# The inverse Fourier step of an output stage: from eight 128-row matmuls per chunk to sixteen 64-row ones in two row groups

## The chip, the cores and the metric

The kernel runs on one core of a Trainium2 chip. A core has TensorE (PE, with its weight loads shown apart as PEld), VectorE (DVE), ScalarE (ACT), GpSimd (POOL) and SyncE (SP), which work side by side and wait for one another through semaphores. The metric is the device time of one execution in microseconds (us).

## What is computed

A hybrid block on 16 images of 96 channels and 64x64 pixels: a normalisation, a Mamba scan layer, and then a layer on 4096 tokens of 96 channels. The part that matters here is the second half of the Fourier mixing in that last layer:

```python
X = jnp.fft.fft(h, axis=1, norm='ortho')                 # h: tokens x 192 hidden channels
xr = relu(X.real * rd - X.imag * idg + rb)
xi = relu(X.imag * rd + X.real * idg + ib)
y = jnp.fft.ifft(xr + 1j * xi, axis=1, norm='ortho').real
o = jnp.einsum('bnh,ch->bnc', y, w2)                     # back to 96 channels, then a batch norm
t = t + bn(o)
t = t + ffn(layer_norm(t))                               # values rounded to an 8-bit float
```

The 4096-point inverse transform is done in two steps of 64 points. The first is in the stage before. The second is the matmul of this case: for each of the 64 columns n2 of the 64x64 token grid, a 64x64 inverse Fourier matrix is applied to 64 numbers, for 192 hidden channels.

## The kernel before

The program is a row of stages, one behind the other: group norm, the scan (the longest, about 6.6 ms), the forward Fourier step (`spectrum_in_stage`), the mixing stage, and `output_stage`, in which the change lies. Each stage is written engine by engine, with the order of every engine written out by hand and semaphores between them.

`output_stage` goes over 16 images; an image is 8 chunks of 512 tokens, so there are 128 chunks. All engines run the function `step(g, i)` once per chunk, through `chunk_steps` (16 steps for two images, a loop over the images between, 16 steps and a drain of 7 more). In one step an engine works on several chunks at different depths: `chunk_behind(g, i, lag)` is the chunk that came `lag` steps earlier. In one step TensorE does, in this order: two of three first feed-forward matmuls (`ps_f`, lag 6), the inverse Fourier step (`ps_y`, lag 0), the centring matmul (`ps_c`, lag 2), the third `ps_f`, the variance matmul (`ps_v`, lag 3), the output projection (`ps_o`, lag 1, two matmuls), and the second feed-forward matmuls (`ps_g`, lag 7, three). All are float32 but `ps_f` and `ps_g`, which are 8-bit floats. The profile leaves numbers out of names: `b_ps_y` is `b3_ps_y`, and `b_y` stands for both `ysb` and `y16`.

The data of the inverse step lie in `dd`: 128 partitions, of which rows 0 to 63 hold the 64 frequencies of an even column n2 and rows 64 to 127 those of the odd column next to it. The moving operand `fi` is a 128x128 matrix made by `np.kron(eye(2), f.T)`: two 64x64 inverse Fourier matrices on the diagonal, zeros elsewhere. A chunk has 8 columns n2, so 4 pairs, and 192 channels are two halves (`hf`) of 96: 8 matmuls with 96 columns of weights from `dd` and 128 moving columns. The result `ps_y` fills two PSUM banks, half 0 in bank 0 and half 1 in bank 1, with the columns n2 in order.

ScalarE copies bank 0 to `ysb[:, k, 0]` (the semaphore `y0`), VectorE bank 1 to `ysb[:, k, 1]` (`y1`). The projection `ps_o` waits for both, ScalarE scales it into `ob`, VectorE adds the residual into `t1` (waiting for `scaled`), and `ps_c` of the next step waits for `t1` (`summed`). GpSimd adds the layer-0 delta into `xt` for the next image in the last four steps of an image, and the final sum in every step.

Of the kernel before, what the change touches and what calls it, by code (L numbers as in the profile page):

```python
# [8 lines left out]
ACT = mybir.ActivationFunctionType  # L9

B, C, H, W = 16, 96, 64, 64
# [32 lines left out]
def stand_apart(eng, passed):  # L44


    eng.sem_inc(passed, 1)
# [1152 lines left out]
def output_stage(nc, x, delta, back, w, out):  # L1200
# [6 lines left out]
    with ExitStack() as ctx:  # L1207
# [9 lines left out]
        dd = sb("b3_dd", [128, 2, NF // 2, DI])  # L1217
# [8 lines left out]
        ysb = sb("b3_y", [C, 2, 2, TC])  # L1226
# [8 lines left out]
        fi = sb("b3_fi", [128, 128])  # L1235
# [11 lines left out]
        ps_y = pb("b3_ps_y", [C, 2, TC])  # L1247
# [10 lines left out]
        passed = sem("b3_passed")  # L1258
# [18 lines left out]
        def by_n2(tile):  # L1277
            return tile.rearrange("c (a n) -> c a n", a=NJ)

        @block.sync  # L1280
        def _(sp):
            n_w = load_consts(sp, s_w, [
                (cen[:, :], w["centre"]), (avg[:, :], w["average"]), (fi[:, :], w["idft1"]),
                (w2[:, 0, :], w["w2"][0]), (w2[:, 1, :], w["w2"][1]), (bn[:, :], w["bn2"]), (wf1[:, :], w["wf1"]),
                (wf2[:, :, :].rearrange("p a b -> p (a b)"), w["wf2"]), (bf1[:, :], w["bf1"]), (bf2[:, :], w["bf2"])])
            assert n_w == 160

            def load(g, b):
                r = g * 2 + b

                wait(sp, inversed, (r - 1) * NCH)
                for par in range(2):
                    for ri in range(2):
                        p0 = 64 * par + 32 * ri
                        sp.dma_start(dd[p0:p0 + 32, b, :, :], back[g, ri, par::2, :, b, :].rearrange("n k c -> k n c"))\
                          .then_inc(dd_in[b], 16)
                wait(sp, summed, (r - 1) * NCH)
                sp.dma_start(xt[:, b, :], xv[g, b]).then_inc(xt_in[b], 16)
                wait(sp, added, r * NCH)
                sp.dma_start(dl[:, :, :], dv[g, b]).then_inc(dl_in, 16)  # L1300

            load(0, 0)
            load(0, 1)
            with sp.Fori(1, G) as g:
                load(g, 0)
                load(g, 1)
# [42 lines left out]
        @block.scalar  # L1349
        def _(act):  # L1350
            act.wait_ge(s_w, 160)
            act.wait_ge(s_set, 1)
            nc.scalar.activation(bn[:, 3:4], bn[:, 3:4], ACT.Sqrt, bias=eps[:, :]).then_inc(s_set, 1)
            nc.scalar.preload_act_table_set("natural_log_exp_and_others")
            act.wait_ge(s_setv, 6)

            def first_layer(at, tiles):

                if at:
                    c, k, r = at  # L1360
                    for m in tiles:
                        wait(act, up, c * 3 + (m + 1))

                        wait(act, relued, c * 3 + (m - 2))
                        nc.scalar.activation(y16[:, m, :], ps_f[:, (3 * k + m) % 2, :], ACT.Copy).then_inc(up16, 1)  # L1365

            def step(g, i):
                at = chunk_behind(g, i, 3)
                if at:
                    c, k, r = at  # L1370
                    wait(act, copied, c + 1)
                    wait(act, varred, c - 1)
                    nc.scalar.activation(sq[:, k % 2, :], tn[:, k % 4, :], ACT.Square).then_inc(squared, 1)
                first_layer(chunk_behind(g, i, 6), (0, 1))
                at = chunk_behind(g, i, 0)
                if at:
                    c, k, r = at
                    wait(act, inversed, c + 1)

                    wait(act, mixed, c - 1)  # L1380
                    nc.scalar.activation(ysb[:, k % 2, 0, :], ps_y[:, 0, :], ACT.Copy).then_inc(y0, 1)
                first_layer(chunk_behind(g, i, 6), (2,))
                at = chunk_behind(g, i, 3)
                if at:
                    c, k, r = at
                    wait(act, varred, c + 1)

                    wait(act, quant, c - 3)
                    nc.scalar.activation(lv[:, k % 4, :], ps_v[:, :], ACT.Ln, bias=eps[:, :]).then_inc(logged, 1)
                at = chunk_behind(g, i, 1)  # L1390
                if at:
                    c, k, r = at
                    wait(act, mixed, c + 1)
                    wait(act, summed, c - 1)
                    nc.scalar.activation(ob[:, k % 2, :], ps_o[:, :], ACT.Identity,
                                         scale=bn[:, 0:1], bias=bn[:, 1:2]).then_inc(scaled, 1)
                at = chunk_behind(g, i, 7)
                if at:
                    c, k, r = at
                    wait(act, down, c + 1)  # L1400
                    wait(act, o_done, c)
                    nc.scalar.activation(g16[:, :], ps_g[:, :], ACT.Copy).then_inc(down16, 1)
                at = chunk_behind(g, i, 3)
                if at and at[1] % 2 == 1:
                    c, k, r = at

                    wait(act, logged, c + 1)
                    pair = lv[:, k % 4 - 1:k % 4 + 1, :]
                    nc.scalar.activation(pair, pair, ACT.Exp, scale=-0.5).then_inc(exped, 2)  # L1409

            chunk_steps(act, step, 7)

        @block.vector
        def _(dve):
# [35 lines left out]
            def step(g, i):  # L1450
                at = chunk_behind(g, i, 5)
                if at:
                    c, k, r = at
                    wait(dve, exped, c + (2 - k % 2))
                    wait(dve, copied, c + 1)

                    wait(dve, up, (c - 1) * 3)
                    stand_apart(dve, passed)
                    nc.vector.tensor_tensor(xq[:, k % 2, :], tn[:, k % 4, :], lv[:, k % 4, :], ALU.mult, saturate=False)\  # L1459
                      .then_inc(quant, 1)  # L1460
                at = chunk_behind(g, i, 0)
                if at:
                    c, k, r = at
                    wait(dve, inversed, c + 1)
                    wait(dve, mixed, c - 1)
                    nc.vector.tensor_copy(ysb[:, k % 2, 1, :], ps_y[:, 1, :]).then_inc(y1, 1)  # L1466
                cast_first_layer(chunk_behind(g, i, 6), (0, 1))
                at = chunk_behind(g, i, 2)
                if at:
                    c, k, r = at  # L1470
                    wait(dve, centred, c + 1)

                    wait(dve, quant, c - 3)
                    nc.vector.tensor_copy(tn[:, k % 4, :], ps_c[:, :]).then_inc(copied, 1)  # L1474
                cast_first_layer(chunk_behind(g, i, 6), (2,))
                at = chunk_behind(g, i, 1)
                if at:
                    c, k, r = at
                    wait(dve, scaled, c + 1)
                    if k % NCH == 0:  # L1480
                        wait(dve, added, r * NCH + NCH)

                    wait(dve, finished, c - 7)
                    nc.vector.tensor_tensor(by_n2(t1[:, k % 8, :]), of_chunk(xt[:, k // NCH, :], k % NCH),  # L1484
                                            by_n2(ob[:, k % 2, :]), ALU.add).then_inc(summed, 1)
                at = chunk_behind(g, i, 7)
                if at:
                    c, k, r = at
                    wait(dve, down16, c + 1)
                    wait(dve, finished, c - 1)  # L1490
                    nc.vector.tensor_scalar(o16[:, k % 2, :], g16[:, :], bf2[:, :], None, ALU.add).then_inc(o_done, 1)  # L1491
# [4 lines left out]
        def _(pe):  # L1496
# [3 lines left out]
            def mm(out_, lhsT, rhs, start=True, stop=True):  # L1500
                return nc.tensor.matmul(out_, lhsT, rhs, start=start, stop=stop)  # L1501
# [11 lines left out]
            def step(g, i):  # L1513
                first_layer(chunk_behind(g, i, 6), (0, 1))
                at = chunk_behind(g, i, 0)
                if at:
                    c, k, r = at
                    b, j = k // NCH, k % NCH
                    if j == 0:
                        pe.wait_ge(dd_in[b], g * 64 + 64)  # L1520

                    wait(pe, y0, c)
                    wait(pe, y1, c)
                    for hf in range(2):
                        for a in range(4):
                            ins = mm(ps_y[:, hf, a * 128:(a + 1) * 128], dd[:, b, 4 * j + a, hf * C:(hf + 1) * C],
                                     fi[:, :])
                    ins.then_inc(inversed, 1)
                at = chunk_behind(g, i, 2)
                if at:  # L1530
# [194 lines left out]
```

## Time and profile before

| | us |
|---|---|
| median of 3 runs | 9333.42 |
| the three runs | 9322.9, 9336.13, 9333.42 |
| the profiled execution | 9342.01 |
| its span, first to last instruction | 9340.3 |

The profile is of one execution. It gives each engine's busy time, groups of like instructions, waits and what ended them, and the chain of work that ended last. One float32 matmul of the program is two MATMUL records (and two LDWEIGHTS records) in the profile; this text calls each a pass. A matmul record is longer than its turn on the engine, since the records of successive matmuls overlap; the distance between starts is the turn. The granted clock (PEclk) is given as a share of 2.4 GHz; its two levels are 2.4 and 1.2 GHz.

### The profile page before, as it was taken

Reading aid. Unit: us, or ns where it says so; the run is one execution under the profiler, and the core shown is the slowest. Engines: PE = TensorE matmul, PEld = TensorE weight load, DVE = VectorE, ACT = ScalarE, POOL = GpSimd, SP = SyncE. Lnnn points to the kernel's source line nnn. Section 1 sums busy time; section 2 is a strip of 40 time slices with the busy share of each in tenths; the row PEclk is TensorE's granted clock in tenths of the full one; section 3 lists DMA queues with packets and bytes.
Section 4 is the critical chain, followed back from the end, with each engine's and each line's share of the span. In section 5 each row is a group of like instructions: output and inputs, shape, how many; then the busy total and the mean of one; then the engine's idle time right before and its main releaser. Section 6 shows DMA issues by size and latency. Waiting matters only on the chain. (4 is left out here: it accounts for less than half of the span.)

```text
span 9340.3 us, 119914 instructions
## 1 busy us (share of the span) xinstructions
PE 8565.4 (92%) x31456; PEld 3075.6 (33%) x31456; DVE 7836.0 (84%) x10019; ACT 5816.2 (62%) x9630; POOL 5548.0 (59%) x2593
## 2 busy tenths in 40 slices
PE   0999999999999999999999999999987979979998
PEld 0222222222222222222222222222223545545554
DVE  5588989888899988888889888888995757758888
ACT  0566666666666666666666666666654645546666
POOL 0467666766677666766677666766674533333333
PEclk9999999999999999999999999999978989999999
DMA  9344444444444444444444444444446875555553
GB/s 264 110 149 148 151 146 148 147 152 144 142 149 153 152 142 153 147 149 143 147 150 152 144 143 151 147 148 142 148 148 145 196 188 150 151 135 126 135 135 88
DMA packets 736741, 1391.47 MB, mean 149 GB/s; under 512 B 40929, under 2 KB 209121, under 8 KB 725698
## 3 DMA queue, kind: packets, MB, share of 16 engines
q1 hardware_dynamic: 715586, 1279.72, 45.4%
q10 hardware_dynamic: 18944, 82.78, 2.4%
q0 software_dynamic: 1792, 25.17, 0.7%
q14 instruction: 373, 3.06, 0.1%
q8 instruction: 46, 0.75, 0.0%
HBM read 1145.35 MB, written 242.16 MB: 149 GB/s over the span
## 5 line engine op out<-in xcount | busy, mean ns | idle before, releaser
L721 POOL TENSOR_TENSOR p<-h,c_t 128x1024 f32<-128x1024 f32 x1536 | 3745.5, 2443 | 2092.8 <-DVE h L681 2083.6
L681 DVE TENSOR_TENSOR_SCAN h<-da,hst,ps_x 128x512 f32<-128x512 f32 x3072 | 3753.7, 1264 | 193.4 <-ACT da L575 182.6
L575 ACT ACTIVATE da<-dtb,a_neg 128x512 f32<-128x512 f32 x3072 | 2045.0, 714 | 1046.3 <-DVE h L681 930.6
L674 DVE TENSOR_TENSOR ps_x<-ps_x,b_t 128x512 f32<-128x512 f32 x3072 | 1975.7, 689 | 422.8 <-PE ps_x L388 418.5
L388 PE MATMUL ps_x<-dtx,xsel 32*128 32x512 f32 x6144 | 1767.0, 652 | 146.9 <-DVE h L681 146.7
L388 PE MATMUL ps_pp<-xin,taps 96*128 96x512 f32 (+1 forms) x4608 | 1708.7, 609 | 39.7 <-DMA xin<-xn_chunks 39.7
L388 PEld LDWEIGHTS ps_pp<-xin,taps 96*128 96x128 f32 (+1 forms) x4608 | 559.4, 162 | 1153.5 <-issue 1067.2
L388 PEld LDWEIGHTS ps_x<-dtx,xsel 32*128 32x128 f32 x6144 | 465.9, 185 | 1399.9 <-DVE h L681 825.5
L388 PE MATMUL ps_pp<-xa,wm 128*128 128x512 f32 (+3 forms) x2048 | 748.2, 680 | 120.7 <-ACT xa L564 53.3
L388 PE MATMUL ps_y<-p,ysel 128*32 128x512 f32 x6144 | 834.7, 616 | 6.4 <-POOL p L721 6.4
L575 ACT ACT_TABLE_LOAD x441 | 565.8, 1283 | 26.1 <-DMA dtb<-dt_rows 14.2
L564 ACT ACT_TABLE_LOAD x380 | 487.5, 1283 | 117.2 <-POOL zs L721 104.1
L1195 POOL TENSOR_TENSOR b_u<-b_u,b_coef 128x384 f32<-128x384 f32 x264 | 264.1, 1000 | 478.0 <-DVE b_u L1171 478.0
L1339 POOL TENSOR_TENSOR b_out<-b_t,b_o 96x512 f32<-96x512 f32 x128 | 179.8, 1407 | 517.1 <-DVE b_o L1491 353.4
L617 ACT ACTIVATE ab<-ps_pp,cols 128x512 f32<-128x512 f32 x192 | 132.1, 688 | 559.8 <-PE ps_pp L388 559.8
L560 ACT ACTIVATE hst<-h,keepcol 128x2 f32<-128x2 f32 x1534 | 434.6, 283 | 0.0
L882 POOL TENSOR_TENSOR b_sum<-b_xt,b_dl 96x512 f32<-96x512 f32 x128 | 286.0, 2235 | 249.4 <-PE b_ps_c L975 214.1
L388 PEld LDWEIGHTS ps_pp<-xa,wm 128*128 128x128 f32 (+3 forms) x2048 | 202.3, 177 | 654.1 <-issue 354.9
L721 POOL TENSOR_TENSOR dtx<-ab,dtx 128x1536 f32<-128x1536 f32 x64 | 222.1, 3470 | 280.7 <-DVE dtx L708 280.7
L1109 ACT ACTIVATE b_q<-b_q 128x384 f32<-128x384 f32 x264 | 138.1, 523 | 369.6 <-DVE b_q L1180 369.6
L388 PE MATMUL ps_pp<-xh,cdiag 128*128 128x512 f32 x768 | 346.9, 601 | 0.0
L1171 DVE TENSOR_TENSOR b_u<-b_ps_r,b_coef 128x384 f32<-128x384 f32 x264 | 147.3, 558 | 207.9 <-PE b_ps_i L1143 207.9
(148 smaller groups left out, 11390.3 us busy)
## 6 DMA issues: line engine op xcount, KB each, us to landing
dtb<-dt_rows SPq DMA_DIRECT2D x3072, 256.0 KB
dt_rows<-dt SPq DMA_DIRECT2D x64, 768.0 KB, 3.8
b_xt<-in_x SPq DMA_DIRECT2D x32, 1536.0 KB, 12.8
b_dl<-delta_chunks SPq DMA_DIRECT2D x32, 1536.0 KB, 17.4
spectrum<-b_fa SPq DMA_DIRECT2D x128, 384.0 KB, 6.0
b_at<-spectrum SPq DMA_DIRECT2D x64, 768.0 KB, 8.9
spectrum_back<-b_dt ACTq DMA_DIRECT2D x32, 1536.0 KB, 5.1
b_dd<-spectrum_back SPq DMA_DIRECT2D x64, 768.0 KB, 13.9
```

Of the source, the lines that this page charges most:

```text
L388: return nc.tensor.matmul(out, lhsT, rhs, start=start, stop=stop)
L560: nc.scalar.mul(hst[:, 2 * sv:2 * sv + 2], h[:, sv % NH, :, TC - 1], keepcol[:, 1 - pv, :])\
L564: return nc.scalar.activation(out, in_, ACT.Silu, bias=bias)
L575: ins = nc.scalar.activation(da[:, s % 2, j, :], dtb[:, s % NDT, j, :], ACT.Exp, scale=a_neg[:, 2 * s + j:2 * s + j + 1])
L674: nc.vector.tensor_tensor(bu[:, j, :], bu[:, j, :], b_t[:, par, b, :], ALU.mult)\
L681: ins = nc.vector.tensor_tensor_scan(h[:, s % NH, j, :], da[:, s % 2, j, :], bu[:, j, :], hst[:, 2 * s + j:2 * s + j + 1], ALU.mult, ALU.add)
L721: return nc.gpsimd.tensor_tensor(out, a, b, op)
L882: nc.gpsimd.tensor_tensor(ts[:, k % 2, :].rearrange("c (a n) -> c a n", a=NJ), tokens, change, ALU.add)\
L1109: nc.scalar.activation(Q[:, m, :], Q[:, m, :], ACT.Relu)
L1171: nc.vector.tensor_tensor(U[:, m, :], ps_r[:, m, 0:N2], c1, ALU.mult).then_inc(u_done, 1)
L1195: nc.gpsimd.tensor_tensor(U[:, m, :], U[:, m, :], c3, ALU.add).then_inc(biased, 1)
L1339: nc.gpsimd.tensor_tensor(of_chunk(ot[:, :], k % NCH), by_n2(t1[:, k % 8, :]), by_n2(o16[:, k % 2, :]), ALU.add).then_inc(finished, 1)
```

## The change

Instead of one matmul on all 128 rows per pair of columns, the two 64-row blocks are multiplied apart: rows 0 to 63 (`par` 0, the even column) write bank 0, rows 64 to 127 (`par` 1, the odd column) write bank 1. So there are 16 matmuls of 64 rows, 96 weight columns and 64 moving columns. The banks no longer hold halves but parities, so that each of the two copies writes every second block of 64 of `ysb`, across both halves. A semaphore increment (`stand_apart`) is put on TensorE between the waits and the first matmul.

```diff
+        def of_half(tile, k, par):
+
+            return tile[:, k, :, :].rearrange("c h t -> c (h t)").rearrange("c (n p t) -> c p n t", p=2, t=64)[:, par]
+
...
-                    nc.scalar.activation(ysb[:, k % 2, 0, :], ps_y[:, 0, :], ACT.Copy).then_inc(y0, 1)
+                    nc.scalar.activation(of_half(ysb, k % 2, 0), ps_y[:, 0, :].rearrange("c (n t) -> c n t", t=64), ACT.Copy).then_inc(y0, 1)
...
-                    nc.vector.tensor_copy(ysb[:, k % 2, 1, :], ps_y[:, 1, :]).then_inc(y1, 1)
+                    nc.vector.tensor_copy(of_half(ysb, k % 2, 1), ps_y[:, 1, :].rearrange("c (n t) -> c n t", t=64)).then_inc(y1, 1)
...
                     wait(pe, y0, c)
                     wait(pe, y1, c)
-                    for hf in range(2):
-                        for a in range(4):
-                            ins = mm(ps_y[:, hf, a * 128:(a + 1) * 128], dd[:, b, 4 * j + a, hf * C:(hf + 1) * C],
-                                     fi[:, :])
+                    stand_apart(pe, passed)
+                    for n in range(8):
+                        hf, a = n // 4, n % 4
+                        for par in range(2):
+                            rows = slice(64 * par, 64 * par + 64)
+                            ins = mm(ps_y[:, par, 64 * n:64 * n + 64], dd[rows, b, 4 * j + a, hf * C:(hf + 1) * C],
+                                     fi[rows, rows])
                     ins.then_inc(inversed, 1)
```

TensorE's order in one step of the full pipeline, before (each row is a group of equal matmuls, with the shape that is written):

```order
L1501 MATMUL b_ps_f<-b_xq,b_wq 128x512 x2
L1501 MATMUL b_ps_y<-b_fi,b_dd 96x128 x8
L1501 MATMUL b_ps_c<-b_t,b_cen 96x512
L1501 MATMUL b_ps_f<-b_xq,b_wq 128x512
L1501 MATMUL b_ps_v<-b_sq,b_avg 96x512
L1501 MATMUL b_ps_o<-b_y,b_w 96x512 x2
L1501 MATMUL b_ps_g<-b_h,b_wq 96x512 x3
```

The same step of the changed kernel:

```order
L1505 MATMUL b_ps_f<-b_xq,b_wq 128x512 x2
L1505 MATMUL b_ps_y<-b_fi,b_dd 96x64 x16
L1505 MATMUL b_ps_c<-b_t,b_cen 96x512
L1505 MATMUL b_ps_f<-b_xq,b_wq 128x512
L1505 MATMUL b_ps_v<-b_sq,b_avg 96x512
L1505 MATMUL b_ps_o<-b_y,b_w 96x512 x2
L1505 MATMUL b_ps_g<-b_h,b_wq 96x512 x3
```

Nothing changes its place: only the group `b_ps_y` has twice as many matmuls with half as many columns each.

## Rows read from the trace of the kernel before

**Rows 1.** The page: span, and busy time of each engine.

```profile
span 9340.3 us, 119914 instructions
PE 8565.4 (92%) x31456; PEld 3075.6 (33%) x31456; DVE 7836.0 (84%) x10019; ACT 5816.2 (62%) x9630; POOL 5548.0 (59%) x2593
```

**Rows 2.** Busy time in the two halves of one image of the output stage.

```profile
core 0: us, PE busy (x) PEld busy (x) DVE busy (x) ACT busy (x) POOL busy (x), PEclk, DMA share, GB/s
8471.10:8497.60 26.50, 26.13 (x121) 14.86 (x120) 22.94 (x45) 19.98 (x35) 5.42 (x4) 1.00 1.01 245
8497.60:8528.40 30.80, 28.12 (x121) 15.47 (x120) 28.45 (x44) 20.28 (x35) 17.17 (x13) 0.94 0.21 42
```

**Rows 3.** The chain of work in one step: start, length, what.

```profile
8605.17 1.75 PE b_ps_y L1501 x16
8606.92 0.86 PE b_ps_c L1501 x2
```

**Rows 4.** Timeline of TensorE in the second half: start, length, what, idle before.

```profile
8506.24 1.16 PE L1501 MATMUL b_ps_c<-b_t,b_cen 96*96 96x512 f32 x2 [2.20 <-DVE b_t L1484]
```

**Rows 5.** Waits in 14 images, 8414.9 to 9248.2 us: total, times, longest.

```profile
PE b_ps_c L1501 <- DVE b_t L1484: 54.0, 52, 2.5
```

**Rows 6.** Durations by tile (`b_y`, `b_ps_y`): min, median and max in ns.

```profile
L1441 DVE TENSOR_SCALAR b_r<-b_y,b_bf x384: 333/348/1385, 8398.3 to 9326.0; 128x512 f16<-128x512 f16 x192
L1466 DVE COPY b_y<-b_ps_y x128: 672/680/693, 8350.1 to 9294.5; 96x512 f32<-96x512 f32 x128
L1381 ACT ACTIVATE b_y<-b_ps_y x128: 579/593/599, 8350.1 to 9294.3; 96x512 f32<-96x512 f32 x128
L1501 PEld LDWEIGHTS b_ps_y<-b_fi,b_dd x2048: 159/163/284, 8346.3 to 9293.1; 128*96 128x96 f32 x187
```

**Rows 7.** Scan stage, 64-row matmuls in two row groups: timeline of TensorE.

```profile
4009.70 0.69 PE L388 MATMUL ps_pp<-zs,wmo 64*128 64x512 f32 x1
4009.71 0.69 PE L388 MATMUL ps_y<-zs,wmo 64*128 64x512 f32 x1
4010.23 0.59 PE L388 MATMUL ps_pp<-zs,wmo 64*128 64x512 f32 x1
```

**Rows 8.** The weight loads of the same matmuls.

```profile
4009.70 0.18 PEld L388 LDWEIGHTS ps_pp<-zs,wmo 64*128 64x128 f32 x1 [0.76 <-issue]
4009.70 0.18 PEld L388 LDWEIGHTS ps_y<-zs,wmo 64*128 64x128 f32 x1
4009.81 0.19 PEld L388 LDWEIGHTS ps_pp<-zs,wmo 64*128 64x128 f32 x1
```

**Rows 9.** Groups, first scan run: matmuls in two column groups by turns.

```profile
L388 PE MATMUL ps_pp<-xin,taps 96*64 96x512 f32 x36 | 7.9, 595 | 0.0
```

**Rows 10.** Forward Fourier stage, timeline of TensorE: into, in and out of 64-row blocks.

```profile
7094.83 1.02 PE L975 MATMUL b_ps_v<-b_sq,b_avg 96*96 96x512 f32 x2
7095.79 0.88 PE L975 MATMUL b_ps_f<-b_h,b_f 64*64 64x384 f32 x8
7096.59 1.10 PE L975 MATMUL b_ps_c<-b_sum,b_cen 96*96 96x512 f32 x2
```

**Rows 11.** The weight loads there, of 64 and of 96 columns.

```profile
7095.79 0.21 PEld L975 LDWEIGHTS b_ps_f<-b_h,b_f 64*64 64x64 f32 x8 [0.79 <-issue]
7096.59 0.24 PEld L975 LDWEIGHTS b_ps_c<-b_sum,b_cen 96*96 96x96 f32 x2 [0.60 <-POOL b_sum L882]
```

**Rows 12.** Records by tile (`b_ps_f`, `b_ps_c`): min, median and max in ns.

```profile
L975 PE MATMUL b_ps_f<-b_h,b_f x1024: 482/494/533, 7091.8 to 7591.9; 64*64 64x384 f32 x171
L1501 PE MATMUL b_ps_c<-b_t,b_cen x256: 590/594/1169, 8371.5 to 9305.7; 96*96 96x512 f32 x128
```

**Rows 13.** Weight loads behind a wait that had emptied TensorE's queue.

```profile
7591.46 0.24 PEld L975 LDWEIGHTS b_ps_f<-b_h,b_f 64*64 64x64 f32 x8 [1.80 <-issue]
```

**Rows 14.** VectorE groups that write without and with a pitch.

```profile
L708 DVE TENSOR_SCALAR dtx<-ab 128x1536 f32<-128x1536 f32 x64 | 59.9, 935 | 7.8 <-ACT ab L623 7.8
L138 DVE TENSOR_SCALAR gn_padded<-gn_x,gn_gm,gn_rs 96x4096 f32<-96x4096 f32 x16 | 38.6, 2410 | 17.9 <-DMA xn_chunks<-gn_padded 17.2
```

## The prediction

> **What bounds the kernel now.** I read the page first, then the two halves of an image in windows, then the chain, the waits and the timeline of the output stage, and last, in other stages, the rows of operations that the change brings in. TensorE is the busiest engine of the whole [rows 1], but the change touches only the output stage, about 950 us of 9340, and there the bound changes within each image. In the first four steps of an image TensorE is busy for 26.13 of 26.50 us, at a granted clock of 1.00, that is at the 2.4 GHz level, while VectorE has 3.6 us to spare [rows 2]. In the last four, GpSimd's work rises from 5.42 to 17.17 us, VectorE's busy time from 22.94 to 28.45, and the steps take 30.80 us [rows 2]. There TensorE stands still: the centring matmul `ps_c` waits for VectorE's residual sum `t` (2.20 us in the step shown) [rows 4], because VectorE's rectifying adds, 348 ns in the median, go up to 1385 [rows 6]. Such waits came 52 times in 14 images, 54.0 us together, so 1.04 us each [rows 5]. Of the 112 steps of these images 60 had none, which is 69 of all 128 if the first and last image are like the others. In those 69 steps a microsecond of TensorE is worth about a microsecond; in the other 59 a shorter `ps_y` only lengthens the wait, and a longer one is covered up to about 1.04 us.
>
> **What is removed.** The chain shows the inverse step as 16 passes in 1.75 us, 0.109 us a turn, with no hole before `ps_c` [rows 3]. `ps_c` takes 0.86 us for two passes of 512 columns, 0.43 each [rows 3], so a pass costs time by its moving columns: 128 columns are 0.107. The loads of the 96 weight columns, records of 163 ns [rows 6], go on beneath the passes before them.
>
> **What comes instead.** 32 passes of 64 columns, each 64/512 of 0.43 = 0.054 us, in two row groups. One behind the other they would take 1.73 us and nothing would be won. But matmuls on 64 rows in different row groups run at the same time: two passes of 512 columns begin 0.01 us apart, and the next pair comes 0.53 us later, with the first load inside that time, where one behind the other they would need 0.86 [rows 7]. A long alternation holds this too, shown for column groups: 36 passes of 512 columns in 7.9 us, 0.22 each instead of 0.43 [rows 9]. So the passes themselves need 16 x 0.054 = 0.86 us.
>
> The weight loads need more. Every new pass has its own load of 96 columns, and these have not become shorter, since half the rows does not halve them: in the 64-row pair the second load of a group begins 0.11 us after the first, for 128 columns [rows 8]. Two 96-column loads together take 0.24 us, of which one record is 0.163, so the second begins 0.08 us after the first [rows 11]; 96/128 of 0.107 gives 0.08 as well. The loads of the two row groups begin together [rows 8], so I take them as parallel: 16 loads in each group, one every 0.08 us, with the 0.054 us passes beneath.
>
> Two borders are added. Before the 64-row block of the forward stage, the last `ps_v` record ends at 7095.85; a record of 594 ns for a turn of 430 has a tail of 0.16 [rows 3, 12], so its turn ended at 7095.69 and the first 64-row load came at 7095.79 [rows 10, 11]: 0.10 us of standstill, and then the load itself, which nothing covers. On the way out, the block's records end at 7096.67, less a tail of 482 ns minus 384/512 of 430, 0.16, so 7096.51, and the next load begins at 7096.59 [rows 10, 12]: 0.08 us, and again an uncovered load of 0.08.
>
> The sum for one chunk: 0.10 + 0.08 + 15 x 0.08 + 0.05 + 0.08 + 0.08 = 1.59 us instead of 1.75, so 0.16 us less. The halved arithmetic does not arrive, because the weight loads become the longer side.
>
> **A rule that speaks against it.** In the rows the loads run beneath a pass of the same rows: with 0.08 for a load and 0.107 for a pass, 16 one after the other would be 3.0 us, and the chain has 1.75 [rows 3]. The Trainium skill, page "TensorE: Matmul & The Clock Gate", section "Part 3: Packing small matmuls — row/col tiling", says that a load overlaps matmuls under way only where its row group is another one. By that rule, as an estimate, each group here would take load and pass in turn, and a chunk 2.40 us; by the row it takes 1.59. The trace of before does not bear the rule out for full rows, and I go by the row, but in the 64-row mode with loads longer than passes no row shows it, so it stays among the rivals.
>
> **The other edits.** The added semaphore increment stands ahead of `ps_y`; queued behind it are only TensorE's own matmuls. TensorE's sequencer runs ahead of the array, `y0` and `y1` of the chunk before were given long before, and nothing is late. If that cover is gone, it costs a share of the 0.16 us. The number of issued instructions in this step doubles. Behind a wait that had emptied the queue, eight loads, with matmuls between them, took 0.24 us, of which the last load alone is 0.13 [rows 11, 13]: 0.11 us for eight, so 0.45 for 32, hidden below 1.59. The same page, section "Part 2: What happens when you issue a matmul", has about 62 ns per matmul where the sequencer does it in its own code; 32 of these would be 1.98 us and a chunk about 2.3, by an estimate; the row is far from it. The copies write blocks of 64 with a pitch. VectorE's write into a padded tile costs 2410 ns for 4096 elements, 0.59 each, and one without a pitch 935 for 1536, 0.61 [rows 14], so 680 ns [rows 6] stays. For ScalarE no row shows a pitch; its copy is 593 ns [rows 6], and with 6.5 us idle of 26.50 [rows 2] even 0.2 us more is hidden. Both copies still start when the last matmul ends, and read one bank each. No DMA, no other matmul and no order changes.
>
> **The sum.** 69 x 0.16 = 11 us less: 9342 - 11 = 9331 for the profiled execution, whose own time is 8.6 us above the median of the runs. So against the median, 9333.4 - 11 = 9322. Its own range is 9313 (all 128 steps gain 0.16, 20 us) to 9333. A measurement of this kernel can tell about 0.2%, 18.7 us, from no change, so this case mostly reads as no change.
>
> **The rivals.**
> - *Loads and passes of one row group in turn* (0.13). A turn is 0.08 + 0.054 = 0.134, a chunk 0.10 + 16 x 0.134 + 0.16 = 2.4 us, 0.65 more than before; 69 x 0.65 = 45, so 9378, slower. For it: no row has loads longer than passes. Against it: the 36-pass alternation and the old `ps_y` both show loads beneath passes [rows 3, 9]. It decides from a turn of 0.09 us on: (1.75 - 0.39) / 15. That is only 0.01 above what I took.
> - *The two groups' loads one behind the other* (0.10). A turn of 0.16 makes 2.8 us, 1.04 more: 69 x 1.04 = 72, and the waits of the other steps are just used up, so 9405. Against it: the loads that begin together [rows 8]; for it: no row shows it under steady load.
> - *The loads stay hidden* (0.13). A turn of 0.054 makes 1.2 us, 0.55 less: 38 us, so 9295, faster. Against it: the 0.08 and 0.11 between loads [rows 8, 11].
> - *The saving turns into waiting everywhere* (0.12). In the first half `ps_c` may be ready for `t` just before VectorE delivers it, since VectorE is already busy for 22.94 of 26.50 us [rows 2]. Then nothing changes: 9333.
>
> My own case has 0.52. The range: from the rival with hidden loads, of which I hold half, 9298, to a little above the first slower one, 9395; the serial loads and the rest are left out, about 0.17. Faster by over 0.2%: 0.13 and 0.05 of my own case, 0.18. Slower by over 0.2%: 0.13 + 0.10 and 0.02 for the unknown clock: it stood at 0.94 in the half with waits [rows 2], and more standstill could lower it. Within 0.2%: 0.57.
>
> **What will show it.** In the profile after, the inverse step should be a group of 32 passes of 64*96 in about 1.4 us from first to last start, starting in pairs, with loads 0.08 us apart in each group, and a hole of about 0.1 us ahead of it and behind it. The first half of an image should fall from 26.5 us to about 25.9, the second half stay near 30.8, the waits of `ps_c` for `t` grow by about 0.16 each. Passes more than 0.09 us apart in a row group would prove me wrong towards slower, passes 0.054 apart towards faster, and a first half that stays at 26.5 with new holes before `ps_c` would say that VectorE takes the gain.

## The result, and the profile after

The changed kernel takes 9369.0 us (median of 12 runs, 9354.27 to 9383.34), the kernel before 9334.33 in the same job (12 runs, 9322.9 to 9349.05): ratio 1.0036, 95% interval [1.0027, 1.0045]. It is slower by some 34 us, where a gain of 11 was forecast; the time lies in the stated range, on its other side.

The page of the changed kernel, to be held against [rows 1]; the last row is the queue by which TensorE fetches its own program (packets, MB, share of 16 engines; 46 packets before). That q8 is TensorE's is read from the runs below: between 8300 and 9340 us, writing out TensorE's loop alone takes it from 14 to 35 loads (e2), and writing out the loops of the three other engines leaves it at 14 (e15):

```profile
span 9367.4 us, 124020 instructions
...
PE 8562.5 (91%) x33504; PEld 3031.0 (32%) x33504; DVE 7822.7 (84%) x10019; ACT 5811.2 (62%) x9630; POOL 5548.8 (59%) x2593
...
q8 instruction: 97, 1.59, 0.1%
```

TensorE has 2048 more matmuls and 2048 more loads, is busy for 3 us less, and the span is 27 us longer. So the change did not give TensorE more time of work: something stands.

**The step itself came out nearly as worked out.** TensorE's timeline in a step that waits for nothing:

```profile
8501.47 0.60 PE L1505 MATMUL b_ps_f<-b_xq,b_wq 96*128 96x512 fp8e5 x2
8502.00 1.57 PE L1505 MATMUL b_ps_y<-b_fi,b_dd 64*96 64x64 f32 x32
8503.50 1.10 PE L1505 MATMUL b_ps_c<-b_t,b_cen 96*96 96x512 f32 x2
8504.44 0.38 PE L1505 MATMUL b_ps_f<-b_xq,b_wq 96*128 96x512 fp8e5 x1
```

and the weight loads of the same step:

```profile
8502.00 1.44 PEld L1505 LDWEIGHTS b_ps_y<-b_fi,b_dd 64*96 64x96 f32 x32 [0.42 <-issue]
```

The same part of a step before:

```profile
8583.94 0.60 PE L1501 MATMUL b_ps_f<-b_xq,b_wq 96*128 96x512 fp8e5 x2
8584.38 1.91 PE L1501 MATMUL b_ps_y<-b_fi,b_dd 128*96 128x128 f32 x16
8586.13 1.02 PE L1501 MATMUL b_ps_c<-b_t,b_cen 96*96 96x512 f32 x2
8586.99 0.38 PE L1501 MATMUL b_ps_f<-b_xq,b_wq 96*128 96x512 fp8e5 x1
```

Read start to start. From the first `ps_f` to the second there are 3.05 us before (0.44 + 1.75 + 0.86) and 2.97 after (0.53 + 1.50 + 0.94). The gain inside `ps_y` is 0.25 us; entering the block costs 0.09, leaving it 0.08, so that some 0.08 us of the predicted 0.16 are left. The 16 pairs of loads take 1.44 us, less one record of 0.16, so one every 0.085 us, not 0.080: 15 turns of 0.005 make the other 0.08.

The records of the two tiles (min, median and max in ns), to be held against [rows 6]:

```profile
L1505 PEld LDWEIGHTS b_ps_y<-b_fi,b_dd x4096: 156/162/282, 8336.0 to 9320.1; 64*96 64x96 f32 x196
L1470 DVE COPY b_y<-b_ps_y x128: 671/680/699, 8338.9 to 9321.6; 96x512 f32<-96x512 f32 x128
L1385 ACT ACTIVATE b_y<-b_ps_y x128: 579/597/601, 8339.0 to 9321.4; 96x512 f32<-96x512 f32 x128
```

The copies with a pitch cost nothing: 680 ns as before, and 597 for 593. From ScalarE's first copy to its last the stage takes 982.4 us here and 944.2 before [rows 6]; these 38.2 us are the whole loss (the stages ahead happened to be 11 us shorter in this execution). The two halves of one image, against [rows 2]:

```profile
8460.20:8486.60 26.40, 25.65 (x185) 13.16 (x185) 22.96 (x46) 19.83 (x36) 5.43 (x4) 1.00 1.04 249
8486.60:8517.30 30.70, 27.42 (x185) 13.71 (x185) 28.35 (x45) 19.88 (x35) 17.11 (x13) 0.94 0.21 44
```

So an image within a pass of the loop is not the place. The loss lies where `chunk_steps` goes round: its loop over image pairs jumps back five times, and each pair of images that holds a jump is 5 to 12 us longer. TensorE's timeline at the first jump, after:

```profile
8572.81 0.81 PE L1505 MATMUL b_ps_g<-b_h,b_wq 128*96 128x512 fp8e5 x3
8580.31 1.01 PE L1505 MATMUL b_ps_f<-b_xq,b_wq 96*128 96x512 fp8e5 x2 [6.68 <-issue]
8581.25 1.54 PE L1505 MATMUL b_ps_y<-b_fi,b_dd 64*96 64x64 f32 x14
8586.80 1.71 PE L1505 MATMUL b_ps_y<-b_fi,b_dd 64*96 64x64 f32 x18 [4.01 <-issue]
8588.43 2.02 PE L1505 MATMUL b_ps_c<-b_t,b_cen 96*96 96x512 f32 x2
8590.24 0.63 PE L1505 MATMUL b_ps_f<-b_xq,b_wq 96*128 96x512 fp8e5 x1
8590.67 1.91 PE L1505 MATMUL b_ps_v<-b_sq,b_avg 96*96 96x512 f32 x2
```

TensorE stands for 6.68 us, does 14 of the 32 passes of an inverse step, and stands again for 4.01, in the middle of a block of matmuls that wait for no semaphore. "issue" says that no other engine is named as the releaser. Behind it `ps_v` takes 1.91 us for two passes instead of 1.02: the 1.2 GHz level. (The granted clock is 0.72 from 8573.6 to 8604 us, and 0.87 around the same jump before, 8585 to 8611.) VectorE in the same place, and then before:

```profile
8582.51 0.69 DVE L1463 TENSOR_TENSOR b_xq<-b_tn,b_lv 96x512 fp8e5<-96x512 f32 x1 [7.35 <-issue]
8588.62 0.69 DVE L1470 COPY b_y<-b_ps_y 96x512 f32<-96x512 f32 x1 [5.43 <-PE b_ps_y L1505]
```

```profile
8592.07 0.69 DVE L1459 TENSOR_TENSOR b_xq<-b_tn,b_lv 96x512 fp8e5<-96x512 f32 x1 [6.01 <-issue]
```

VectorE stands at the jump in both kernels, for 6.0 to 6.9 us at the five jumps before and 6.45 to 7.35 after. (At the four later jumps before, the profile writes ScalarE's `b_lv` for "issue": its semaphore rose last, but what VectorE needs of it was given steps earlier. e10, with the same VectorE program, has "issue" at all five.) Before, that is all: TensorE has gone on and waits 2.4 us for it:

```profile
8593.00 1.01 PE L1501 MATMUL b_ps_f<-b_xq,b_wq 96*128 96x512 fp8e5 x2 [2.41 <-DVE b_xq L1459]
```

After, VectorE has to wait 5.43 us more, for the torn inverse step. TensorE's own waits hold most of the loss. In 14 images, 8414.9 to 9248.2 us before and 8403.4 to 9275.6 after (total, times, longest), before and then after:

```profile
PE b_ps_f L1501 <- DVE b_xq L1459: 13.8, 5, 2.9
```

```profile
PE b_ps_f L1505 <- issue: 28.5, 5, 6.7
PE b_ps_y L1505 <- issue: 18.0, 5, 4.1
```

So 46.5 us of standing at the five jumps have taken the place of 13.8 us of waiting: 32.7 of the 38.2 us. Most of the rest is matmuls that took longer: start to start, less the waits, TensorE's matmuls in these images take 767.8 us after and 763.2 before, at a mean granted clock of 0.93 and 0.97. The queue q8 between 8300 and 9340 us tells the two kernels apart, after and then before:

```profile
q8 instruction: 64, 1.05, 0.5%
```

```profile
q8 instruction: 14, 0.23, 0.1%
```

Before, TensorE's program is fetched as the loop is entered and left, and for the 630 us between not at all. After, it is fetched all the way, in blocks of 16 KB.

### The profile page after: what moved, and what is told of

It reads as the page before. It is cut to its first block and busy times, and to the rows that moved or that the text cites. A ratio compares the mean times of both kernels' runs of the same rounds, so it can differ in the third digit from the quotient of the medians.

```text
span 9367.4 us, 124020 instructions
## 1 busy us (share of the span) xinstructions
PE 8562.5 (91%) x33504; PEld 3031.0 (32%) x33504; DVE 7822.7 (84%) x10019; ACT 5811.2 (62%) x9630; POOL 5548.8 (59%) x2593
```

## The experiments

**Theory "code"**: the doubled instructions make TensorE's loop too long to stay on the core, so that each jump back waits for blocks of the program. **Rival "clock or borders"**: the 64-row block, its borders and the shorter step cost time themselves, at the jump above all, where TensorE stands and falls to 1.2 GHz. The stage length is from ScalarE's first copy of `ps_y` to its last in the profiled execution; PEclk is the mean granted clock over it; q8 are the loads between 8300 and 9340 us. Each ratio is to runs of the kernel before in the same job, whose medians went from 9334.09 to 9340.22 us. End-to-end times carry the scatter of the stages ahead, so both columns are read together; a stage length is of one execution, and its first image, ahead of every jump, took 61.2 to 64.8 us with the same inverse step, so that a few us between two stage lengths mean little.

| kernel | median us | ratio to before, 95% | stage us | PEclk | q8 |
|---|---|---|---|---|---|
| before | 9334.33 | | 944.2 | 0.96 | 14 |
| changed | 9369.0 | 1.0036 [1.0027, 1.0045] | 982.4 | 0.92 | 64 |
| e1 changed, TensorE straight | 9346.66 | 1.0014 [1.0005, 1.0023] | 962.8 | 0.92 | 51 |
| e2 before, TensorE straight | 9327.76 | 0.9995 [0.9985, 1.0005] | 948.5 | 0.96 | 35 |
| e3 before, TensorE's loop doubled | 9349.95 | 1.0015 [1.0006, 1.0024] | 957.8 | 0.96 | 40 |
| e4 blocks in every second image | 9343.43 | 1.0010 [1.0001, 1.0019] | 957.8 | 0.93 | 17 |
| e5 changed, row groups one after the other | 9417.17 (one run) | | 1026.4 | 0.94 | 62 |
| e6 changed, four engines straight | 9298.36 | 0.9959 [0.9945, 0.9972] | 922.4 | 0.93 | 51 |
| e7 before, four engines straight | 9312.44 | 0.9967 [0.9957, 0.9978] | 916.8 | 0.97 | 35 |
| e9 e1 with fillers in six steps | 9350.67 | 1.0008 [0.9999, 1.0017] | 956.9 | 0.95 | 51 |
| e10 before with the same fillers | 9342.6 | 1.0003 [0.9994, 1.0012] | 949.1 | 0.98 | 14 |
| e11 e1 with fillers behind the jump | 9339.73 | 1.0006 [0.9997, 1.0015] | 960.1 | 0.93 | 51 |
| e12 e2 with the same fillers | 9335.95 | 1.0003 [0.9994, 1.0012] | 948.2 | 0.96 | 35 |
| e13 e1, old step behind the jump | 9343.79 | 1.0001 [0.9993, 1.001] | 955.4 | 0.94 | 50 |
| e14 changed, all straight but TensorE | 9370.48 | 1.0031 [1.002, 1.0042] | 988.9 | 0.90 | 64 |
| e15 before, all straight but TensorE | 9308.55 | 0.9969 [0.9957, 0.9981] | 917.5 | 0.96 | 14 |

### Is it the program's length? Straight code, and a longer loop without a changed matmul (e1, e2, e3)

```diff
+def chunk_steps_straight(eng, step, steps_after):
+    for g in range(G):
+        for i in range(2 * NCH + (steps_after if g == G - 1 else 0)):
+            step(g, i)
...
-    chunk_steps(pe, step, 7)
+    chunk_steps_straight(pe, step, 7)
```

> The changed kernel, but TensorE's program of the output stage is written out for all 128 steps, with no loop to turn back in. Theory 'code': TensorE's loop over two images grew from 485 to 614 built instructions, is no longer kept on the core, and at each of the 5 turns TensorE stands some 11 us for its code. Then the holes of 4 to 7 us before the inverse step at the turns are gone, and the time falls by about 35 us to 9325 to 9337 (ratio to before 0.999 to 1.000). Theory 'blocks': the 64-row blocks themselves cost the 35 us, in borders and uncovered loads spread over all steps. Then the time stays at 9360 to 9375 (1.003 to 1.004).

> The kernel before with the same writing out of TensorE's steps, as a control. 'Code': its loop was kept on the core, so nothing is won by leaving the loop: 9328 to 9340 (0.9995 to 1.0005), unless running straight costs code loads of its own, which would show as holes on TensorE. 'Blocks' expects the same.

e3 leaves every matmul of the kernel before as it is and makes the loop's body four images long:

```diff
-    with eng.Fori(1, G - 1) as g:
-        for i in range(2 * NCH):
-            step(g, i)
+    with eng.Fori(0, (G - 2) // 2) as h:
+        for part in range(2):
+            for i in range(2 * NCH):
+                step(h * 2 + (part + 1), i)
```

> The kernel before, with TensorE's loop body in the output stage doubled to four images (32 steps, about 970 built instructions, 2 turns in place of 5). Not one matmul differs. 'Code': the body can't stay on the core, code is loaded all through the stage, and each turn makes TensorE stand for some 11 us, of which about 6 lie over a standstill of VectorE that was there already: 8 to 25 us slower (1.001 to 1.0025). 'Blocks': no difference (1.000).

Measured: e1 takes 20 us off the stage and 0.0022 off the ratio, 21 us, which is more than half of the loss but ends above the forecast of "code"; e2 cannot be told from the kernel before. e3 is slower by 0.0015, though no operation differs, and its waits of TensorE in 8400 to 9280 us name the place (total, times, longest), at its two jumps:

```profile
PE b_ps_f L1513 <- issue: 13.0, 2, 6.8
...
PE b_ps_c L1513 <- issue: 3.9, 2, 2.1
```

So a longer loop alone brings the standing at the jump. In e1 no such row is left, and yet it is 14 us of stage behind e2: there is a second cost.

The straight kernels also show the size. They fetch 51 and 35 blocks; 16 x 16384 bytes for 4096 more records (2048 matmuls and 2048 loads) are 64 bytes a record, and by an estimate, an eighth of these loads, a pair of images is about 6.4 blocks after and 4.4 before.

### What the fetching costs by itself (e14, e15, against e6 and e7)

VectorE stands at the same jumps and may cover a part of it. So the others were written out straight, with TensorE straight too (e6, e7) or with its loop (e14, e15), each by the diff above for the engines named.

> The changed kernel with the steps of TensorE, VectorE, ScalarE and GpSimd in the output stage all written out, no turn on any of them. Leaving TensorE's loop alone gave back some 22 of 35 us. If VectorE's standstill of 5.6 us at each turn is also code that is loaded after the jump, it goes too: 25 to 35 us less than with TensorE alone straight, 9310 to 9322 (0.998). If straight code has to be waited for just as much, nothing changes: 9340 to 9350.

> The same for the kernel before. With the turns gone: 9300 to 9312 (0.997). Theory 'clock' (the shorter inverse step leaves TensorE standing longer where it waits for VectorE, its granted clock stays low for longer, and the matmuls behind run at half speed) expects the changed kernel of this pair to stay some 5 to 15 us slower than this one, with twice the time at 1.2 GHz. Theory 'code alone' expects the two to be equal, or the changed one 3 to 10 us faster by its shorter inverse step.

> The changed kernel with the programs of VectorE, ScalarE and GpSimd written out straight and TensorE's loop kept. Nothing but TensorE then stands at a turn, so this shows what its code loads cost by themselves. Theory 'code': some 64 loads by TensorE's instruction queue within the stage, 7 to 11 us of standing at each of 5 turns, none of it under a standing VectorE: the stage 35 to 50 us longer than with all four engines straight (922.4 us), so 957 to 972 us, and 9333 to 9348 us. Rival 'code loads only cost because VectorE stands at the same time': the stage within 10 us of 922 us, 9298 to 9310 us.

> The kernel before with the programs of VectorE, ScalarE and GpSimd written out straight and TensorE's loop kept. Its loop stays on the core (some 13 to 15 loads by TensorE's instruction queue within the stage), so both theories expect no standing of TensorE at the turns: stage 912 to 922 us, 9300 to 9315 us, as with all four engines straight (916.8 us and 9312.4 us). If this kernel is slower than that by 10 us or more, TensorE's turn costs time without any load of code, and the price that the run beside this one gives to code is too high by as much.

Measured: with blocks and TensorE's loop the stage is 988.9 us, with straight code 922.4: 66.5 us, 13 a jump, more than the 35 to 50 expected; by the two ratios 0.0072, 67 us. With the old step the same pair is 917.5 and 916.8. TensorE's waits in e14, 8408.8 to 9288.6 us, and then VectorE's:

```profile
PE b_ps_f L1512 <- issue: 31.8, 5, 6.8
PE b_ps_y L1512 <- issue: 19.0, 5, 4.5
```

```profile
DVE b_y L1477 <- PE b_ps_y L1512: 61.0, 5, 13.4
```

TensorE stands 10.2 us a jump, and VectorE waits 12.2 for the inverse step behind it. Nobody else stands there now, so it is TensorE's loop with the added code that stops the stage. The jumps of the kernel before, VectorE's above all, cost it 944.2 - 916.8 = 27.4 us; in the changed kernel they lie beneath TensorE's, since e14, without them, is not shorter than the changed kernel. So 982.4 - 922.4 = 60.0, less 27.4, plus the 5.6 between e6 and e7, is the 38.2 us lost. This sum comes out by its construction and tests nothing; that its 32.6 us for the jumps are the 32.7 of TensorE's own waits is the check. End to end, e14 missed its forecast of 9333 to 9348 us as well.

### With nothing standing at the jump, is the new step worth anything? (e6 against e7)

Windows of the two halves of one image, e6 and then e7:

```profile
8803.40:8829.50 26.10, 25.74 (x185) 13.31 (x186) 23.44 (x45) 19.72 (x36) 5.10 (x4) 1.00 1.06 252
8829.50:8861.50 32.00, 29.11 (x185) 14.22 (x186) 30.02 (x45) 19.85 (x35) 17.15 (x13) 0.89 0.20 43
```

```profile
8813.20:8839.10 25.90, 25.90 (x121) 14.84 (x120) 23.15 (x45) 19.87 (x34) 5.32 (x4) 1.00 1.06 253
8839.10:8871.30 32.20, 28.09 (x121) 15.38 (x120) 30.22 (x45) 20.01 (x34) 17.17 (x13) 0.95 0.20 43
```

and TensorE's waits for `t`, 8398 to 9250 us in e6 and 8411 to 9266 in e7:

```profile
PE b_ps_c L1512 <- DVE b_t L1495: 50.7, 34, 3.9
```

```profile
PE b_ps_c L1508 <- DVE b_t L1491: 49.8, 27, 3.7
```

Over images 4 to 12, counted from 0, the nine take 523.0 us in e6 and 522.2 in e7, so 58.1 and 58.0 each, from ScalarE's copies. The shorter step gains nothing, and for two reasons. In the first halves, at a granted clock of 1.00, the saving turned into waiting: the nine take 234.5 and 234.9 us, with 3.3 us of waits in e6 and 0.5 in e7. In the second halves the waits are not longer (32.1 and 34.5 us), but the granted clock is 0.89 or 0.90 in eight of the nine in e6, where it is 0.95 in all nine of e7, and the matmuls take longer for it: 288.4 and 287.4 us. Over the whole stage the mean clock is 0.93 and 0.97, as it is lower in every kernel with the new step. What in the new step lowers it is not shown. The 5.6 us between the two stages are mostly the first three images (179.8 and 174.9 us). The intervals of the two ratios overlap, so neither is shown to be the faster; both beat the kernel before and the changed one. Of theory "clock", the lower clock came and the 5 to 15 us did not.

### The second cost: the step behind VectorE's jump (e4, e9 to e13)

e4 puts the blocks, with copies to match, in every second image alone, so that the loop's length lies between the two:

```diff
+                    if b == 0:
                         for n in range(8):
...
+                    else:
+                        for hf in range(2):
+                            for a in range(4):
+                                ins = mm(ps_y[:, hf, a * 128:(a + 1) * 128], dd[:, b, 4 * j + a, hf * C:(hf + 1) * C],
+                                         fi[:, :])
```

> The 64-row blocks in the even images only, the 128-row matmuls with their old copies in the odd ones: TensorE's loop body is halfway, about 550 built instructions. 'Code': all or nothing. Either the body still fits, no holes at the turns, and 9328 to 9336 (1.000), or it doesn't, and the loss is nearly whole, 9355 to 9370 (1.002 to 1.004). 'Blocks': half of the loss, about 9351 (1.0018), spread over the even images.

Measured: 17 loads, so this loop, some 5.4 blocks a pair, stays; no wait of TensorE for "issue" is left; and the stage is still 957.8 us. The images that begin behind a jump, which hold the blocks, take 65.3 to 66.7 us against 62.4 to 64.7 before. The time, 9343.43 us, lies between the two forecasts of "code" (9328 to 9336 and 9355 to 9370 us); "blocks" had 9351. As in e1, the loss is on average 2 to 3 us a jump and is not fetching by TensorE. e1's rows at a jump (TensorE):

```profile
8954.80 1.57 PE L1512 MATMUL b_ps_y<-b_fi,b_dd 64*96 64x64 f32 x32
8959.80 2.02 PE L1512 MATMUL b_ps_c<-b_t,b_cen 96*96 96x512 f32 x2 [3.43 <-DVE b_t L1495]
...
8962.04 1.92 PE L1512 MATMUL b_ps_v<-b_sq,b_avg 96*96 96x512 f32 x2
8963.75 3.35 PE L1512 MATMUL b_ps_o<-b_y,b_w 96*96 96x512 f32 x4
```

and e2's:

```profile
9088.89 3.31 PE L1508 MATMUL b_ps_y<-b_fi,b_dd 128*96 128x128 f32 x16
9093.69 1.10 PE L1508 MATMUL b_ps_c<-b_t,b_cen 96*96 96x512 f32 x2 [1.50 <-DVE b_t L1491]
...
9094.84 1.02 PE L1508 MATMUL b_ps_v<-b_sq,b_avg 96*96 96x512 f32 x2
9095.70 1.88 PE L1508 MATMUL b_ps_o<-b_y,b_w 96*96 96x512 f32 x4
```

The quick step stands 3.43 us for `t`, and `ps_c`, `ps_v` and `ps_o` then run at 1.2 GHz; the step of before, here at 1.2 GHz, stands 1.50, and they run at 2.4. The step behind the jump, from one of ScalarE's copies of `ps_y` to the next, takes 8.7 to 10.2 us at all five jumps of e1, and 7.0 at two of e2's five, 8.7 to 10.4 at three. Two pairs tried to keep TensorE at work with matmuls whose result is overwritten, ahead of the wait for `t`:

```diff
+                    wait(pe, copied, c)
+                    stand_apart(pe, passed)
+                    for _ in range({1: 2}.get(i % (2 * NCH), 0)):
+                        mm(ps_c[:, 0:4 * C], cen[:, :], wf1[:, :])
                     wait(pe, summed, c + 1)
-                    wait(pe, copied, c)
```

(e11 and e12; e9 and e10 have `{0: 2, 12: 2, 4: 1, 5: 1, 6: 1, 14: 1}`.)

> The changed kernel with TensorE straight (9347 us so far), and work added: ahead of the centring matmul, in the 6 of 16 steps in which it waits longest for VectorE, one or two matmuls of 384 columns whose result is overwritten at once (0.64 us each, 8 in two images). Theory 'clock': TensorE stands less, the time at 1.2 GHz falls from 113 us to under 60, and though there is more work the time falls by 5 to 15 us, to 9332 to 9342. Rival 'borders' (the holes and uncovered loads round the 64-row blocks are the rest of the loss): the work only adds, 9345 to 9365.

> The same added matmuls in the kernel before, as a control. 'Clock': it too spends 58 us of the stage at 1.2 GHz; that falls to under 30, and the time by 0 to 10 us, 9324 to 9334. 'Borders': no gain, 9334 to 9350.

> The first filling put its matmuls one step too early: the long wait of the centring matmul comes in the step after VectorE's turn. Now the changed kernel with TensorE straight has two added matmuls of 384 columns in that step alone (14 more matmuls in the stage). Theory 'clock': the shorter inverse step leaves TensorE standing 3.4 us right behind VectorE's standstill, the clock stays at 1.2 GHz through the matmuls that follow, and that step takes 9.1 us instead of 7.0, six times over, 13 us. With the added work the clock comes back as in the kernel before, the step falls to about 7.0 us and the stage from 963 to about 950. Rival 'borders': the step stays at 9 us or more and the stage at 960 to 968.

> The same 14 matmuls in the kernel before with TensorE straight, whose clock comes back after the turn by itself (step of 7.0 us, stage 948.5). Both theories: no gain, the stage at 947 to 957, and 9328 to 9338.

Measured: e9's fillers lift the mean clock from 0.92 to 0.95, and the stage falls by 6 us against e1, while the same fillers cost the kernel before 5 us (e10); end to end neither shows a gain beyond its interval. They stood in the step ahead of the one meant. In e11 they stand in it, and don't bring the clock back:

```profile
8952.07 2.84 PE L1512 MATMUL b_ps_c<-b_wf,b_cen 96*96 96x384 f32 x4 [0.83 <-DVE b_tn L1485]
8954.70 1.91 PE L1512 MATMUL b_ps_c<-b_t,b_cen 96*96 96x512 f32 x2
```

Four passes of 384 columns took 2.84 us, 0.71 each, so they ran at 1.2 GHz themselves, and so did what came next; the step stayed at 9.1 to 9.6 us. The forecast that a busier TensorE would give the 14 us back failed, and that the clock alone is the second cost is not shown by any run.

e13 takes back the shorter step itself where it seemed to cost: e1 with the 128-row step, and its copies, in the one step of sixteen behind the jump.

```diff
+                    if k != 1:
                         for n in range(8):
...
+                    else:
+                        for hf in range(2):
+                            for a in range(4):
+                                ins = mm(ps_y[:, hf, a * 128:(a + 1) * 128], dd[:, b, 4 * j + a, hf * C:(hf + 1) * C],
+                                         fi[:, :])
```

> The changed kernel with TensorE's program written out straight, and with the inverse step of before (16 passes of 128 rows, and its copies) in one step of each image's sixteen alone: the second, which follows VectorE's turn of the loop. Theory 'the quicker step is lost at the turn': with straight code that second step took 9.1 us where the kernel before takes 7.0, six times in the stage, and TensorE stands and then runs at the lower granted clock in it; with the longer step back there, it should fall to about 7.0, the stage from 962.8 us to about 950, and the time to 9328 to 9338. Rival 'the cost is in every step (the borders of the blocks)': fifteen of the sixteen steps keep the blocks, so the second step stays at 9 us or the loss shows up in another, the stage stays at 960 to 966 us, and the time at 9342 to 9352.

Measured: 955.4 us, between the two forecasts. Half of the 14 us came back for one step in sixteen, 4.1 us of it in the five steps meant, so the shorter step behind VectorE's jump seems to have a part in it; these are single profiles, and end to end e13 cannot be told from e1. The step behind the jump fell to 6.8 us at one jump, 8.5 and 8.6 at two, and stayed above 10 at two. What decides which of these it is stays open.

### Do the pairs run at the same time? (e5)

```diff
-                    for n in range(8):
-                        hf, a = n // 4, n % 4
-                        for par in range(2):
+                    for par in range(2):
+                        for n in range(8):
+                            hf, a = n // 4, n % 4
```

> The changed kernel with its 16 matmuls in another order: first the eight of rows 0 to 63, then the eight of rows 64 to 127, so that the two row groups can meet only in the middle. If the pairs that run together are what brings 32 passes down to 1.4 us, the inverse step becomes about twice as long, 32 passes every 0.085 us, 2.6 to 2.8 us, and the kernel some 60 to 90 us slower than the changed one. If the passes would be as quick in any order, nothing changes.

```profile
8498.23 2.64 PE L1505 MATMUL b_ps_y<-b_fi,b_dd 64*96 64x64 f32 x32
```

Measured: 2.64 us instead of 1.57 for the same passes. One run took 48 us more than the changed kernel, less than the 60 to 90 expected. By turns, the two row groups do run side by side. In one group alone a pass comes every 0.077 us, (2.64 - 0.25) / 31, less than load and pass in turn (0.134).

## Why the prediction was wrong

**The step that failed** is "The number of issued instructions in this step doubles", which I priced at 0.45 us of issue and called hidden. The issue is hidden. What it left out is that the instructions have to be on the core. `chunk_steps` is a loop, and 32 more records in each of 16 steps took its body from about 4.4 blocks of 16 KB to 6.4. The first stays once it is fetched; the second is fetched again in each pass (14 loads against 64), and each jump back then costs 10.2 us of standing and 13 us of stage (e14 against e6). In the changed kernel a part is beneath VectorE's own standstill: TensorE stands 46.5 us at the five jumps, where it waited 13.8 before. The trace of before held the warning, in the "issue" of VectorE's jumps and in the 14 loads of TensorE's queue, neither of which I read.

The Trainium skill, page "Runtime: NRT & Kernel Launch", section "Instruction fetch mechanics", says that an engine's program comes in blocks of 16 KiB with 256 instructions, that running on into the next one is mostly hidden, and that a taken branch to a block that is not held waits for it. The traces agree on all three: loads of 16 KB and 64 bytes a record, no standing in straight code (e1), 10.2 us at a jump (e14). The same section of the Trainium skill gives TensorE 128 KiB, eight blocks; by an estimate from that the loop of 6.4 blocks would have stayed, and it did not.

**The gain of a step** was mis-sized: 0.08 us instead of 0.16, because loads come every 0.085 us instead of 0.080. The entry (0.09 for 0.10), the exit (0.08) and the copies were right. The 69 steps would have been worth 5.5 us by this.

**"The saving turns into waiting everywhere"**, a rival at 0.12, is half of what happens away from the jumps (58.1 and 58.0 us an image in e6 and e7). It holds in the first halves: my step "in those 69 steps a microsecond of TensorE is worth about a microsecond" failed, since VectorE was near enough behind for the waits to take it (3.3 us of them instead of 0.5). In the second halves it was the clock, 0.89 or 0.90 instead of 0.95 in eight of nine images, and not more waiting.

**"In the other 59 a shorter `ps_y` only lengthens the wait"** failed behind the jump: there the shorter step went with a longer low clock, about 2.5 us a jump, in e1 and e4 alike, partly undone by e13. Why the clock stays lower with the new step is open. I had put the clock at 0.02.

The rivals on the loads fell: serial groups by the pairs and e5, load and pass in turn and hidden loads by the 0.085.

## What to carry to other kernels

Count instructions when an edit splits matmuls inside a loop: if the engine's instruction queue in the profile is silent during the loop, its code stays on the core, and an edit that makes it longer can end that. At a jump back VectorE stood 6 to 7 us here in either kernel and TensorE, once its loop was too long, 10, so write a loop out straight where its jump is on the path: that alone was worth 0.3 to 0.4% (e6, e7, e15), more than the matmuls could give. Splitting into row groups pays only as far as weight loads don't set the pace, and a shorter step pays only where nothing else is just behind it and the clock stays up: look at the granted clock of each half, and not only at the waits.

## What the runs showed of the hardware

- TensorE's loop stayed on the core at about 4.4 and 5.4 blocks of 16 KB, and not at 6.4 (14 and 17 loads against 64; the sizes are estimates from the 35 and 51 loads of the straight code).
- VectorE stood 6.0 to 6.9 us at each jump before, and not in straight code; the stage fell by 27 us. That its own fetching is the cause was not tried by itself, and no queue shows it: the profile's other instruction queue has 42 loads in this stretch with the loops of VectorE, ScalarE and GpSimd (before) and without them (e15).
- Into a block of two 64-row groups TensorE lost 0.09 us, and in the matmul behind it 0.08. Loads of 96 columns in two groups came every 0.085 us, beneath passes of the same group.
- Copies that write blocks of 64 with a pitch cost as much as whole ones: 680 ns on VectorE as before, 597 for 593 on ScalarE.
- The granted clock of the stage was lower with the 64-row step in every pair: 0.92 for 0.96 with TensorE straight, 0.93 for 0.97 with four engines straight.
